# A kernel of ternary products behind a small conditioning: its first small input, one transfer, becomes two

## Chip, cores and metric

The kernel runs on the 8 cores of one Trainium2 chip. Every core works on 4 of the 32 batch rows with the whole of the weights and without talk between the cores. The metric is the device time of one execution in microseconds, that of the slowest core; for several executions their median stands.

## What is computed

The reference, cut to what matters (B = 32, C = 64, T = 512, hidden 2048):

```python
def ternary(w):                                  # groups of 64 along the flattened weight
    wg = w.astype(bfloat16).reshape(-1, 64)
    scale = clip(mean(abs(wg), -1, keepdims=True), 1e-8)
    return (clip(round(wg / scale), -1, 1) * scale).reshape(w.shape)

w = cond_weights[subjects]                       # (B, 64, 64), one of 8 matrices a row
y = einsum('bct,bcd->bdt', x, w) + fside[subjects][:, :, None]
h = square(relu(einsum('bsd,hd->bsh', y, ternary(W_fc))))
hn = h * rsqrt(mean(square(h), -1, keepdims=True) + eps)
out = x + einsum('bsh,dh->bsd', hn, ternary(W_proj))
```

## The kernel before

A core has 256 rows (4 batch rows by 64 channels) of 512 columns, as two tiles of 128 partitions (`MT` = 2). Three kinds of input come in. `small` is one array of 128 rows of 582 words, put together by the host: two columns of subjects for each partition, four of the same subjects for eight partitions (`S_BATCH` on), 64 of `fside` (`S_SIDE` on), and from column 70 (`S_COND`) the conditioning weights, 512 floats. `x` comes as two tiles. `w_all` is the two large weights in 13 chunks, nine of the first product and four of the projection.

The transfers are on two queues. SyncE issues `small` (L259), then the two tiles of x (L261), and at the end the two stores of `out`. GpSimd issues the 13 weight chunks (L270), which turn to bf16 on the way.

The order of every engine is written out by hand, and every engine runs its own list in program order; semaphores tie the lists together. Of VectorE: constants; a wait for `small_in` (L481); `itok_f` (L482), `onehot8` (L483) and two `onehot` (L487), which need the subjects alone; then for each tile `cond_mul` (L493), the conditioning weights times the one-hot row, and `cond_sel` (L497), its sum over the subjects. Behind these stands the stream over the weight chunks: `absolute(c)` (L407) when chunk c is in, `half(c)` (L413) from the group means that PE makes, `shift(c)` (L421), `difference(c)` (L429), and `scale` or `scale_direct` (L437, L444) after ScalarE's `digit(c)` (L292), which turns the difference to -1, 0 or 1.

ScalarE waits for `small_in` too, makes four `bias_rhs` rows (L338) from `fside`, then copies each `cond_sel` into the block-diagonal `cond_w` (L348) and goes on to `digit(0)`. PE runs 14 matmuls on zeros (L689), then `y_product(0)` (L696; it waits for x tile 0 and for `cond_w` of tile 0), `means(0)` (L627), `y_product(1)`, `means(1)`, the bias, and then the products `z` (L643) and the projection (L680) with the means of later chunks between them.

Of the kernel before, what the change touches and what calls it, by code (L numbers as in the profile page):

```python
# [79 lines left out]
def build_adaln_ffn(nc, small, x, w_all, out):  # L80
# [7 lines left out]
    S_BATCH, S_SIDE, S_COND = MT, MT + B, MT + B + C  # L88
    x_tiles = x.rearrange("(m p) t -> p m t", p=P)

    with ExitStack() as ctx:
        def sb(name, shape, dt):
            return ctx.enter_context(nc.sbuf_tensor(name, shape, dt))
# [4 lines left out]
        def sem(name):  # L98
            return ctx.enter_context(nc.semaphore(name))
# [36 lines left out]
        small_sb = sb("small_sb", [P, S_COND + C * N_SUBJ], I32)  # L136
# [22 lines left out]
        w_in = [sem(f"w_in{c}") for c in range(NC)]  # L159
        x_in = [sem(f"x_in{m}") for m in range(MT)]  # L160
        small_in = sem("small_in")
        stored = sem("stored")
        pool_consts = sem("pool_consts")
        dve_consts = sem("dve_consts")
# [84 lines left out]
        def wait_wt_free(eng, c):  # L249

            kind, q, _, _ = CHUNKS[c]
            if kind == "proj" and NQ + q >= W_BUFS:
                eng.wait_ge(z_mm, 4 * (NQ + q - W_BUFS + 1))
# [2 lines left out]

        @block.sync
        def _(sp):
            sp.dma_start(small_sb[:, :], small).then_inc(small_in, 16)  # L259
            for m in range(MT):  # L260
                sp.dma_start(x_sb[:, m, :], x_tiles[:, m, :]).then_inc(x_in[m], 16)  # L261
            for m in range(MT):
                sp.wait_ge(rows_ready, m + 1)
                sp.dma_start(out[m * P:(m + 1) * P, :], x_sb[:, m, :]).then_inc(stored, 16)
            sp.wait_ge(stored, 16 * MT)
# [136 lines left out]
        def _(dve):  # L402
# [85 lines left out]
                                        ALU.is_equal).then_inc(cond_step, 1)  # L488
            shape = [P, C, N_SUBJ]
            cond = small_sb[:, S_COND:].bitcast(F32).rearrange("p (d n) -> p d n", n=N_SUBJ)  # L490
            for m in range(MT):
                dve.wait_ge(cond_step, 3 + m)
                nc.vector.tensor_tensor(cond_mul[:, m, :, :], cond,  # L493
                                        onehot[:, m, :].unsqueeze(1).to_broadcast(shape),
                                        ALU.mult).then_inc(cond_step, 1)
                dve.wait_ge(cond_step, 4 + m)
                nc.vector.tensor_reduce(cond_sel[:, m, :], cond_mul[:, m, :, :], AX.X, ALU.add  # L497
                                        ).then_inc(picked, 1)
# [121 lines left out]
        def _(pe):  # L620
# [10 lines left out]
            def first_product(c, i):  # L631

                _, q, a, _ = CHUNKS[c]
                if i == 0:
                    wait_final(pe, c)
                    if q >= 2:
                        pe.wait_ge(relu_done, q - 1)
                j = a + i
                for t in range(TILES):
                    if c == 0 and t % 2 == 0:  # L640
                        pe.wait_ge(y_lo_ready, t // 2 + 1)
                    for y in (y_hi, y_lo):
                        mm = nc.tensor.matmul(z_ps[:, q % 2, j * ROWS:(j + 1) * ROWS], fc_stationary(q, j, t),  # L643
                                              y[:, t, :], start=(t == 0 and y is y_hi),
                                              stop=(t == TILES - 1 and y is y_lo))
                mm.then_inc(z_mm, 1)
# [22 lines left out]
            def projection(c, j):  # L669

                _, q, _, _ = CHUNKS[c]
                if j == 0:
                    pe.wait_ge(h_lo_ready, q + 1)
                    pe.wait_ge(widened, by_scalar(c))
                if j == tiles_to_widen(c):
                    pe.wait_ge(direct_ready, by_vector(c))
                for m in range(MT):
                    rows = slice(m * P, (m + 1) * P)
                    for h_part in (h_hi, h_lo):
                        mm = nc.tensor.matmul(acc_ps[:, m, :], h_part[:, q, j, rows],  # L680
                                              tiled(final_of(c))[:, j, :],
                                              start=(q == 0 and j == 0 and h_part is h_hi),
                                              stop=(q == NQ - 1 and j == 3 and h_part is h_lo))
                    if q == NQ - 1 and j == 3:
                        mm.then_inc(acc_full, 1)
# [91 lines left out]
def build_program(nc, rows, t, n_subj, c):  # L777
    def arg(name, shape, dt, kind="ExternalInput"):
        return nc.dram_tensor(name, shape, dt, kind=kind).ap()

    build_adaln_ffn(
        nc,
        arg("small", [P, rows // P + rows // c + c + c * n_subj], I32),
        arg("x", [rows, t], F32),
        arg("w_all", [P * NQ * 2 * QUAD], F32),
        arg("out", [rows, t], F32, "ExternalOutput"),
    )
# [55 lines left out]
```

## Time and profile before

| what | us |
|---|---|
| median of 3 runs | 65.39 (65.02 to 65.68) |
| the profiled execution | 64.78 |
| its span, slowest core (core 7) | 63.0 |
| spans of the 8 cores | 62.4 to 63.0 |
| busy on core 7: PE, VectorE, ScalarE | 53.7, 50.4, 43.3 |

The span goes from a core's first instruction to its last; the execution's own time is 1.78 us longer. All later rows are of this one execution. A busy time is the sum over the instructions of an engine, and says nothing on whether another engine waited for it; for that there are the chain that ended last and the idle times, each with what ended it.

### The profile page before, as it was taken

How to read it: one execution, taken by the hardware profiler on the slowest of the kernel's cores; microseconds unless marked ns; L12 is line 12 of the kernel's file. 1: busy time of each engine (PE TensorE's matmuls, PEld its weight loads, DVE VectorE, ACT ScalarE, POOL GpSimd, SP SyncE). 2: the span in 40 equal slices, each digit the busy share in tenths (PEclk: the TensorE clock that was granted, in tenths of full speed). 3: DMA queues.
4: the chain of work that ended last, by engine and by line, in shares of the span. 5: the costliest groups of instructions: out<-in, count | busy, mean ns of one | idle time of the engine just before them, and what ended most of it. 6: DMA issues, size and time to landing. Idle time of an engine off the chain costs nothing.

```text
span 63.0 us, 941 instructions; the slowest of 8 cores (62.4 to 63.0 us)
## 1 busy us (share of the span) xinstructions
PE 53.7 (85%) x326; PEld 41.1 (65%) x326; DVE 50.4 (80%) x100; ACT 43.3 (69%) x49; POOL 9.5 (15%) x23
## 2 busy tenths in 40 slices
PE   2998099898998999989999969999999994999700
PEld 0332098238855999939799748975888893988300
DVE  4418988999999999999999999997499209993440
ACT  5606633900497999999999999999999997600000
POOL 3999970000000000000000000000005000004000
PEclk9999999999999999999999999999999999999998
DMA  0599999999999999999800000000001950000044
GB/s 0 86 285 174 140 176 159 151 174 142 164 152 180 187 169 172 193 169 159 156 16 0 0 0 10 0 0 0 5 0 31 206 96 0 0 0 0 0 165 168
DMA packets 2740, 6.12 MB, mean 97 GB/s; under 512 B 304, under 2 KB 560, under 8 KB 2736
## 3 DMA queue, kind: packets, MB, share of 16 engines
q0 software_dynamic: 2016, 4.72, 47.8%
q1 hardware_dynamic: 720, 1.35, 7.2%
q8 instruction: 2, 0.03, 0.2%
q14 instruction: 2, 0.02, 0.1%
HBM read 9.21 MB, written 0.52 MB: 155 GB/s over the span
## 4 chain that ended last, share of the span: by engine, by line
PE 28%; DVE 25%; issue 15%; DMA 14%; ACT 12%; DVEq 1%; ACTq 0%
PE z_ps L643 10%; DVE w_diff L429 8%; DMA h<-h 7%; PE acc_ps L680 7%; DMA small_sb<-small 7%; PE mean_ps L627 6%; ACT w_tern L292 3%; PE z_ps L696 3%; ACT h L324 3%; ACT wt L299 3%; DVE w_abs L407 3%; DVE w_tern L437 3%; DVE h_lo L461 2%; ACT h L313 2%; DVE wt L444 1%
## 5 line engine op out<-in xcount | busy, mean ns | idle before, releaser
L292 ACT ACTIVATE w_tern<-w_diff 128x1024 int16<-128x1024 bf16 (+2 forms) x13 | 16.3, 1251 | 5.7 <-DVE w_diff L429 5.6
L643 PE MATMUL z_ps<-y_hi,wt 128*128 128x256 f32 x64 | 16.5, 296 | 0.2 <-ACT wt L299 0.2
L643 PE MATMUL z_ps<-y_lo,wt 128*128 128x256 f32 x64 | 15.6, 282 | 0.0
L680 PE MATMUL acc_ps<-wt,h_hi 128*128 128x512 f32 x32 | 13.2, 412 | 1.5 <-DVE wt L444 0.9
L643 PEld LDWEIGHTS z_ps<-y_hi,wt 128*128 128x128 f32 x64 | 12.2, 190 | 1.1 <-ACT wt L299 0.7
L680 PE MATMUL acc_ps<-wt,h_lo 128*128 128x512 f32 x32 | 12.5, 392 | 0.0
L643 PEld LDWEIGHTS z_ps<-y_lo,wt 128*128 128x128 f32 x64 | 12.2, 191 | 0.1
L429 DVE TENSOR_TENSOR w_diff<-w_raw,w_off 128x1024 int16<-128x1024 int16 (+2 forms) x13 | 10.5, 808 | 0.1
L299 ACT CAST wt<-w_tern 128x1024 fp32r<-128x1024 bf16 (+1 forms) x8 | 9.6, 1200 | 0.8 <-DVE w_tern L437 0.7
L627 PE MATMUL mean_ps<-w_abs,block_mean 128*128 128x256 bf16 (+2 forms) x52 | 9.2, 299 | 1.0 <-DVE w_abs L407 0.9
L689 PE MATMUL acc_ps<-warm 128*128 128x512 bf16 x26 | 8.1, 453 | 1.2 <-DVE warm L464 1.2
L444 DVE TENSOR_TENSOR wt<-w_tern,w_half 128x512 fp32r<-128x512 int16 (+1 forms) x9 | 8.3, 922 | 0.0
L680 PEld LDWEIGHTS acc_ps<-wt,h_hi 128*128 128x128 f32 x32 | 6.0, 188 | 3.2 <-DVE wt L444 1.1
L270 POOL DMA_DIRECT2D w_raw<-w_all x13 | 7.2, 559 | 0.8 <-POOLq L820 0.8
L413 DVE TENSOR_SCALAR w_half<-mean_ps 128x256 bf16<-128x256 f32 (+2 forms) x13 | 6.3, 484 | 1.1 <-PE mean_ps L627 0.9
L627 PEld LDWEIGHTS mean_ps<-w_abs,block_mean 128*128 128x128 bf16 x52 | 4.0, 97 | 4.7 <-DVE w_abs L407 3.1
L437 DVE TENSOR_TENSOR w_tern<-w_tern,w_half 128x1024 bf16<-128x1024 int16 (+1 forms) x8 | 6.3, 786 | 1.0 <-ACT w_tern L292 0.9
L680 PEld LDWEIGHTS acc_ps<-wt,h_lo 128*128 128x128 f32 x32 | 6.0, 188 | 1.0
L281 POOL DMA_DIRECT2D h<-h x1 | 0.9, 892 | 38.2 <-ACT h L324 38.2
L407 DVE TENSOR_SCALAR w_abs<-w_raw 128x1024 int16<-128x1024 int16 (+2 forms) x13 | 6.3, 481 | 0.0
L689 PEld LDWEIGHTS acc_ps<-warm 128*128 128x128 bf16 x26 | 2.7, 112 | 4.8 <-issue 2.5
L461 DVE TENSOR_TENSOR h_lo<-h,h_hi 128x1024 fp32r<-128x1024 f32 x4 | 4.9, 1219 | 0.0
(53 smaller groups left out, 52.4 us busy)
## 6 DMA issues: line engine op xcount, KB each, us to landing
w_raw<-w_all POOLq DMA_DIRECT2D x4, 512.0 KB, 21.6
w_raw<-w_all POOLq DMA_DIRECT2D x7, 256.0 KB, 12.9
x_sb<-x SPq DMA_DIRECT2D x2, 256.0 KB, 5.2
h<-h POOLq DMA_DIRECT2D x1, 512.0 KB, 4.6
out<-x_sb SPq DMA_DIRECT2D x2, 256.0 KB, 2.1
small_sb<-small SPq DMA_DIRECT2D x1, 291.0 KB, 4.2
w_raw<-w_all POOLq DMA_DIRECT2D x2, 128.0 KB, 6.5
```

The source lines that it names most:

```text
L270: pool.dma_start(raw(c), w_all[P * first_column(c):P * (first_column(c) + columns(c))] .rearrange("(p n) -> p n", p=P)).then_inc(w_in[c], 16)
L292: nc.scalar.activation(part(w_tern, c).bitcast(I16), part(w_diff, c).bitcast(BF16), ACT.Tanh, scale=DIGIT_SCALE).then_inc(digit_ready, 1)
L299: nc.scalar.copy(final_of(c)[:, 0:n], part(w_tern, c)[:, 0:n]).then_inc(widened, 1)
L407: nc.vector.tensor_scalar(part(w_abs, c).bitcast(I16), raw(c).bitcast(I16), 0x7FFF, None, ALU.bitwise_and).then_inc(abs_ready, 1)
L413: nc.vector.tensor_scalar(w_half[:, c, 0:n], mean_ps[:, 0:n], HALF_FLOOR, None, ALU.max).then_inc(half_ready, 1)
L429: nc.vector.tensor_tensor(tiled(part(w_diff, c)), tiled(raw(c)).bitcast(I16), w_off[:, c % D_BUFS, 0:n].unsqueeze(1).to_broadcast([P, TILE ...
L437: nc.vector.tensor_tensor(t, t.bitcast(I16), half_of(c, n), ALU.mult).then_inc(scaled, 1)
L444: nc.vector.tensor_tensor(tiled(final_of(c))[:, n:, :], digits[:, n:, :], half_of(c, TILES - n), ALU.mult).then_inc(direct_ready, 1)
L627: mm = nc.tensor.matmul(mean_ps[:, 0:n], block_mean[:, :], tiled(part(w_abs, c))[:, t, :], start=(t == 0), stop=(t == TILES - 1))
L643: mm = nc.tensor.matmul(z_ps[:, q % 2, j * ROWS:(j + 1) * ROWS], fc_stationary(q, j, t), y[:, t, :], start=(t == 0 and y is y_hi), stop=(t ...
L680: mm = nc.tensor.matmul(acc_ps[:, m, :], h_part[:, q, j, rows], tiled(final_of(c))[:, j, :], start=(q == 0 and j == 0 and h_part is h_hi), ...
L689: nc.tensor.matmul(warm_ps, warm[:, 0:P], warm[:, :], start=True, stop=True)
```

## The change

The one transfer of `small` becomes two. The first takes columns 0 to 69 (subjects and `fside`, 280 bytes a row) and keeps the semaphore `small_in`. The second takes the 512 columns of the conditioning weights (2048 bytes a row) and has a semaphore of its own, `cond_in`. VectorE waits for `cond_in` ahead of the first `cond_mul`. Nothing else is changed.

```diff
--- before.py
+++ after.py
@@ -159,6 +159,7 @@
         w_in = [sem(f"w_in{c}") for c in range(NC)]
         x_in = [sem(f"x_in{m}") for m in range(MT)]
         small_in = sem("small_in")
+        cond_in = sem("cond_in")
         stored = sem("stored")
         pool_consts = sem("pool_consts")
         dve_consts = sem("dve_consts")
@@ -256,7 +257,8 @@
 
         @block.sync
         def _(sp):
-            sp.dma_start(small_sb[:, :], small).then_inc(small_in, 16)
+            sp.dma_start(small_sb[:, 0:S_COND], small[:, 0:S_COND]).then_inc(small_in, 16)
+            sp.dma_start(small_sb[:, S_COND:], small[:, S_COND:]).then_inc(cond_in, 16)
             for m in range(MT):
                 sp.dma_start(x_sb[:, m, :], x_tiles[:, m, :]).then_inc(x_in[m], 16)
             for m in range(MT):
@@ -488,6 +490,7 @@
                                         ALU.is_equal).then_inc(cond_step, 1)
             shape = [P, C, N_SUBJ]
             cond = small_sb[:, S_COND:].bitcast(F32).rearrange("p (d n) -> p d n", n=N_SUBJ)
+            dve.wait_ge(cond_in, 16)
             for m in range(MT):
                 dve.wait_ge(cond_step, 3 + m)
                 nc.vector.tensor_tensor(cond_mul[:, m, :, :], cond,
```

## Rows read from the trace of the kernel before

**Rows 1.** The page: span, and busy time (share) by engine, core 7

```profile
span 63.0 us, 941 instructions; the slowest of 8 cores (62.4 to 63.0 us)
...
PE 53.7 (85%) x326; PEld 41.1 (65%) x326; DVE 50.4 (80%) x100; ACT 43.3 (69%) x49; POOL 9.5 (15%) x23
```

**Rows 2.** Chain that ended last, core 7: start us, us, what

```profile
0.75 4.19 DMA small_sb<-small
...
4.96 0.17 DVE itok_f L482
...
5.25 0.38 DVE onehot L487 x2
...
5.65 0.70 DVE cond_mul L493
...
7.81 1.13 PE z_ps L696 x8
```

**Rows 3.** Timeline, VectorE, core 7: start us, us, instruction [idle before <- releaser]

```profile
9.64 0.29 DVE L407 TENSOR_SCALAR w_abs<-w_raw 128x512 int16<-128x512 int16 x1
...
38.88 0.69 DVE L407 TENSOR_SCALAR w_abs<-w_raw 128x2048 int16<-128x2048 int16 x1
```

**Rows 4.** Timeline, VectorE, core 0

```profile
3.69 0.17 DVE L482 CAST itok_f<-small_sb 128x2 f32<-128x2 int32 x1 [0.29 <-DMA small_sb<-small]
...
7.85 0.29 DVE L407 TENSOR_SCALAR w_abs<-w_raw 128x512 int16<-128x512 int16 x1 [0.83 <-DMA w_raw<-w_all]
...
9.15 0.29 DVE L407 TENSOR_SCALAR w_abs<-w_raw 128x512 int16<-128x512 int16 x1
...
38.39 0.69 DVE L407 TENSOR_SCALAR w_abs<-w_raw 128x2048 int16<-128x2048 int16 x1
```

**Rows 5.** Timeline, VectorE, core 6

```profile
9.34 0.29 DVE L407 TENSOR_SCALAR w_abs<-w_raw 128x512 int16<-128x512 int16 x1 [0.25 <-DMA w_raw<-w_all]
...
38.60 0.69 DVE L407 TENSOR_SCALAR w_abs<-w_raw 128x2048 int16<-128x2048 int16 x1
```

**Rows 6.** Spans of the cores, with their mean granted TensorE clock

```profile
core 0: 62.7 us, clock 0.990
...
core 4: 62.6 us, clock 1.000
...
core 6: 62.8 us, clock 0.991
core 7: 63.0 us, clock 0.996
```

**Rows 7.** Timeline, VectorE, core 2

```profile
4.91 0.18 DVE L482 CAST itok_f<-small_sb 128x2 f32<-128x2 int32 x1 [1.52 <-DMA small_sb<-small]
```

**Rows 8.** Timeline, PE, core 4, from 7 to 8 us

```profile
7.19 1.05 PE L696 MATMUL z_ps<-cond_w,x_sb 128*128 128x128 f32 x7 [0.50 <-DMA x_sb<-x]
```

**Rows 9.** DMA issues, core 7: times, KB each, median us from issue to landing

```profile
out<-x_sb SPq DMA_DIRECT2D x2, 256.0 KB, 2.1
```

**Rows 10.** SyncE's queue, core 7, 1.5:2.5 and 3.5:4.5 us: packets, MB, engines' share

```profile
q1 hardware_dynamic: 10, 0.02, 21.7%
...
q1 hardware_dynamic: 161, 0.31, 83.8%
```

**Rows 11.** Timeline of issues, SyncE's and GpSimd's queues, core 7

```profile
0.75 0.38 SPq L259 DMA_DIRECT2D small_sb<-small  x1
...
1.18 0.90 SPq L261 DMA_DIRECT2D x_sb<-x  x2
...
1.26 0.71 POOL L270 DMA_DIRECT2D w_raw<-w_all  x1 [0.81 <-POOLq L820]
...
2.33 6.46 POOL L270 DMA_DIRECT2D w_raw<-w_all  x12
```

**Rows 12.** Core 7, issue to landing: both x tiles; weight chunk 1

```profile
DMA to landing us min/median/max: 4.4/5.2/6.1
...
DMA to landing us min/median/max: 6.9/6.9/6.9
```

## The prediction

> **What bounds the kernel now.** I read the spans of the cores first, then the chain that ended last on core 7 (the slowest), then VectorE's timeline on several cores, then the waits and landings of the transfers at the start. The profiled execution took 64.78 us for a span of 63.0 us, so 1.78 us lie outside the span, and I leave those alone. The median of the runs shown, 65.39 us, is 0.61 us above that execution. The sum below is made on the 63.0 us span, and its difference is then put on the median.
>
> Over the whole span PE is busy 85% and VectorE 80% [rows 1], which says little about the first ten microseconds, and those are all that the change touches. The chain of core 7 begins with the transfer of `small_sb`: issued at 0.75, landed at 4.94 us. Then come `itok_f`, the one-hot rows, the first `cond_mul` at 5.65, and the first `y_product` on PE at 7.81 [rows 2]. Between the landing and `cond_mul` lie 0.71 us of work that needs only the subjects, which are 8 bytes a partition of the 2328 that have to land. That is what the change can take out of the chain.
>
> How does a later front reach the end? VectorE runs in program order, and `absolute(1)` (L407) is a good mark, as it lies behind the whole conditioning. On core 7 it starts at 9.64 and `absolute(12)` at 38.88, 29.24 us later [rows 3]. On core 0 the same two stand at 9.15 and 38.39, again 29.24 [rows 4]. On core 6 they stand at 9.34 and 38.60, 29.26 apart [rows 5]. So from 9 us on the cores run alike, only shifted: neither the weight stream nor PE swallows an offset of 0.3 to 0.5 us. The spans say the same: span less `absolute(1)` is 53.4 on core 7, 53.5 on core 6, 53.55 on core 0 [rows 3 to 6]. I therefore count a shift of this mark one for one.
>
> But the cores do not wait for the same thing. On core 7 the subjects land at 4.94, on core 2 as late (first used at 4.91) [rows 2, 7]; I call these two the late cores. On core 0 they are used from 3.69, after a wait of only 0.29, and VectorE then stands idle 0.83 us before `absolute(0)`, for the first weight chunk [rows 2, 4]. On core 6 it is the second chunk, with 0.25 us of waiting at 9.34 [rows 5]. On core 4 it is x: PE begins `y_product(0)` at 7.19 when x lands, after 0.50 us of waiting [rows 8]. The time is that of the slowest core, so a gain on core 7 counts only down to the next one: 62.8 on core 6 [rows 6].
>
> **The change part by part.** *The first transfer.* It is now 128 rows of 280 bytes (35 KB of the 291). Its landing is in no row. Not before 2.85: an output store of 256 KB on this queue takes 2.1 us from issue with nothing else moving [rows 9], and 0.75 + 2.1 = 2.85. Not after 4.94 on core 7, where the larger one lands now. Early packets are slow there: 10 packets in 1.5 to 2.5 us at 21.7% of 16 engines are 0.35 us of engine time each, against 161 in 3.5 to 4.5 us, 0.08 us each [rows 10]. They are of the same size, so at the start it is not bytes that set the pace, and I don't scale the landing by bytes. I take about 4 us, between the ends. To hide all of the 0.71 us it must land before the conditioning weights by that much.
>
> *The conditioning weights* become the second issue of SyncE. The issues stand 0.43 us apart (0.75 and 1.18) [rows 11]. Earliest landing: 4.94, if the bytes in front of it decide, which are unchanged. Latest: the queue carries 128 more packets and 16 more semaphore writes, 144 at 161 per us [rows 10], 0.9 us, so 5.84. I take one issue pitch, 4.94 + 0.43 = 5.37, the row nearest to what is done. Then `cond_mul` starts at 5.39 in place of 5.65: a gain of 0.26 us on core 7. The ends are a gain of 0.69 and a loss of 0.21.
>
> *The moved arithmetic.* `itok_f`, `onehot8` and two `onehot` keep their instructions and run under the flight of the weights. Without that cover they cost the 0.71 us that they cost now, nothing more. ScalarE's `bias_rhs` also starts sooner; it stands ahead of `cond_w` and has no further reader on the path.
>
> *The new wait* on `cond_in` stands just ahead of `cond_mul`, where VectorE already waits for `cond_step`; between the end of `onehot` and `cond_mul` there is 0.02 us now [rows 2]. One more satisfied wait costs 0 to 0.02; I take 0. Queued behind it are both `cond_mul` and `cond_sel`, then `absolute(0)`; ScalarE's `cond_w` and PE's `y_product(0)`, with `means(0)` behind that, wait for them in turn. If the weights land late, all of these slip together.
>
> *The two x transfers* are moved back one issue, 0.43 us; bounds 0 (the queue was full anyway) to the same 0.9 us. On core 7 x0 lands at 1.18 + 4.4 = 5.58 and x1, issued about 0.45 later, at 1.63 + 6.1 = 7.73 [rows 11, 12]; they are read from 7.81 and later [rows 2], so 0.43 is hidden there. On core 4 it isn't: 62.6 + 0.43 = 63.03, just what core 7 has now [rows 6, 8]. I take half a pitch for core 4, since its x0 waited 6.0 us in a queue of unchanged bytes: 62.8. GpSimd's queue issues its first weight chunk at 1.26 and is not moved [rows 11]; its packets share the engines. The output stores wait for `rows_ready` and don't see the change.
>
> *The sum.* Core 7: 63.0 - 0.26 = 62.74. It could not go below 62.6, as its own second weight chunk, issued at 2.33, lands 6.9 us later, at 9.23, against 9.64 for `absolute(1)` [rows 3, 11, 12]. Core 6 is not waiting for the conditioning: 62.8. Core 4: 62.8. The slowest then has 62.8, 0.2 us less than now: 64.58 for this execution, 65.39 - 0.2 = 65.2 us for the median.
>
> The Trainium skill, page "DMA: Bandwidth & Descriptors", section "Rules for kernel authors", speaks against the change: many small transfers should be joined into one large one, as below 64 KB one pays mostly overhead. The new first transfer has 35 KB, so by that rule it buys little and costs nearly what a full one does; the sum by it is that of the second or third case below, 65.4 to 65.9, against 65.2 by the rows alone.
>
> **The ways it could go.**
>
> *A, the gain of the late cores, cut off by the others* (as summed): 65.2 us. For it: the 0.71 us stand on the chain of core 7. Against it: both transfers must land as taken. Chance 0.45.
>
> *B, no change, the split doesn't do what it says*: the small transfer lands no sooner than the large one did (4.94), because the first packets cost time by their number. `cond_mul` then starts at 4.94 + 0.71 = 5.65, as now. For it: equal packets at 0.35 and 0.08 us [rows 10]. Against it: on core 0 the same transfer is in by 3.69 [rows 4], so the start isn't slow everywhere. Time 65.4. Chance 0.25.
>
> *C, slower, x is late*: the 144 additional packets push x back by up to 0.9 us. On the core that already waits for x, `y_product(0)` goes from 7.19 to 8.09 and 62.6 becomes 63.5, 0.5 above the slowest now: 65.9. It decides from 0.4 us of delay on (63.0 less 62.6); between, core 7 with weights at 5.84 would give +0.2, 65.6. For it: core 4's wait [rows 8] and the 0.43 that is certain at issue. Against it: x has over 1 us of room on core 7. The rule of the Trainium skill named above is on this side. Chance 0.2.
>
> *D, more gain*: the weights land at 4.94 after all, and with fewer x packets in the way the weight chunks come some 0.3 us sooner too, so that core 6 moves with the rest: -0.4, 65.0. Chance 0.1.
>
> **How the numbers follow.** The prediction is A, 65.2 us. The runs before lie from 65.02 to 65.68, 0.3 to either side of their median; with that around the cases, 64.8 to 65.8 leaves out the low part of D and the top of C, not over 2 in 10. A alone would be 64.9 to 65.5. One per cent is 0.65 us, about what a measurement of this kernel can tell from no change. Faster by more needs D with a lucky set of runs (a third of 0.1) and some of A: 0.06. Slower by more needs the top of C and an unlucky set: 0.06. Within 1%: 0.88.
>
> **What would show it.** In the profile after: on the late cores `itok_f` before 4.3 us, and the first `cond_mul` near 5.4 in place of 5.65, with a wait on the second transfer just before it. SyncE issues at 0.75, 1.18, 1.61, 2.05. `absolute(1)` of the late cores near 9.4 and its distance to `absolute(12)` still 29.2. More cores that wait for weight chunks or x before `absolute(1)`. B is right if `itok_f` is as late as now on the late cores, C if `y_product(0)` is released by x on more cores and later. I am wrong altogether if the distance of 29.2 changes, for then a shift of the front isn't passed on.

## The result, and the profile after

The changed kernel takes 66.97 us (median of 6, 66.63 to 69.9) against 65.48 us (median of 6, 65.02 to 65.79) for the kernel before. Ratios here and below are of undisturbed runs alone, or of all where none was undisturbed; this one is 1.0212, 95% interval 1.0141 to 1.0283, which on 65.39 us is 66.8. The prediction was 65.2 us, with 64.8 to 65.8 around it. The change makes the kernel about 2% slower, for which the prediction had a chance of 0.06. Three of the seven executions on record took 69.7 to 69.95 us, with core 5 or 6 at a clock of 0.914 to 0.925; the kernel before, in the 53 executions whose cores are on record, never took more than 66.51 us and never had a clock below 0.965. No trace of the three is on record, so why is not shown.

The profiled execution took 66.63 us. First its page: the span, the busy time by engine, and the DMA issues (KB each, median us from issue to landing).

```profile
span 64.8 us, 943 instructions; the slowest of 8 cores (63.2 to 64.8 us)
...
PE 54.9 (85%) x326; PEld 41.5 (64%) x326; DVE 50.5 (78%) x100; ACT 43.6 (67%) x49; POOL 9.5 (15%) x23
...
x_sb<-x SPq DMA_DIRECT2D x2, 256.0 KB, 6.4
...
small_sb<-small SPq DMA_DIRECT2D x1, 256.0 KB, 4.0
...
small_sb<-small SPq DMA_DIRECT2D x1, 35.0 KB, 1.9
```

The 35 KB land 1.9 us after issue and the conditioning weights 4.0 us. But x takes 6.4 us in the median, against 5.2 before [rows 12]. The engines' busy times are nearly as in [rows 1]; only PE has 1.2 us more, on core 5 here.

The issues of SyncE on core 7, start and duration:

```profile
0.75 0.38 SPq L260 DMA_DIRECT2D small_sb<-small  x1
1.18 0.42 SPq L261 DMA_DIRECT2D small_sb<-small  x1
...
1.65 0.89 SPq L263 DMA_DIRECT2D x_sb<-x  x2
```

They stand within 0.06 us of where the prediction put them. Before, x was issued from 1.18, ahead of GpSimd's first weight load at 1.26 [rows 11]; now it is issued from 1.65, behind it.

VectorE on core 7, the core on which the change was meant to work (rows as in [rows 3]):

```profile
3.99 0.69 DVE L496 TENSOR_TENSOR cond_mul<-small_sb,onehot 128x512 f32<-128x512 f32 x1
...
9.70 0.29 DVE L409 TENSOR_SCALAR w_abs<-w_raw 128x512 int16<-128x512 int16 x1
...
39.07 0.68 DVE L409 TENSOR_SCALAR w_abs<-w_raw 128x2048 int16<-128x2048 int16 x1
```

The first `cond_mul` starts 1.66 us earlier (5.65 before, [rows 2]), and yet `absolute(1)` is later, 9.70 against 9.64 [rows 3]. Where the gain went is best seen on core 4. First PE, then VectorE, each with the idle time ahead and what ended it:

```profile
8.10 1.16 PE L699 MATMUL z_ps<-cond_w,x_sb 128*128 128x128 f32 x8 [2.02 <-DMA x_sb<-x]
9.10 0.39 PE L630 MATMUL mean_ps<-w_abs,block_mean 128*128 128x128 bf16 x4
```

```profile
9.52 0.29 DVE L415 TENSOR_SCALAR w_half<-mean_ps 128x128 bf16<-128x128 f32 x1 [1.27 <-PE mean_ps L630]
...
9.96 0.28 DVE L409 TENSOR_SCALAR w_abs<-w_raw 128x512 int16<-128x512 int16 x1
```

PE stands idle 2.02 us for x tile 0, `means(0)` is behind `y_product(0)` in PE's list, `half(0)` waits 1.27 us for the means, and `absolute(1)` is behind `half(0)`. Before, the same product started at 7.19 [rows 8]. The product was released by x on one core of eight before, on seven of eight now. Tile 0 of x now lands at 7.3 to 8.3 us, 7.80 in the mean of the eight cores; before it landed at 4.4 to 7.2, 5.34 in the mean. That is 2.46 us later, for an issue 0.47 us later. `absolute(1)` moved from 9.29 to 9.95 in the mean, 0.66 us. (A second profile of the kernel before, told below, has 4.72 and 9.60, so single profiles differ by 0.6 and 0.3 us with nothing changed.)

A second input is late as well. `absolute(1)` needs weight chunk 1, issued at 2.33 as before; it lands at 9.66 in the mean of the cores, and landed at 9.04 (9.17 in the second profile). Core 0 has x tile 0 at 7.29, and yet the chain that ended last there runs through this chunk:

```profile
2.33 7.74 DMA w_raw<-w_all
...
10.10 0.30 DVE w_abs L409
```

On cores 0, 1, 3, 5 and 7 `absolute(1)` starts 0.02 to 0.03 us after the chunk is in (before, on cores 1, 3, 4 and 6). On core 7 the chunk is in at 9.68. With that landing core 7 could have won nothing over its 9.64, however early x had come.

The spans of the cores with their granted clock:

```profile
core 0: 64.1 us, clock 0.967
core 1: 63.4 us, clock 1.000
...
core 3: 64.1 us, clock 0.973
...
core 5: 64.8 us, clock 1.000
core 6: 63.4 us, clock 0.994
```

On cores 1, 4, 6 and 7 the distance from `absolute(1)` to `absolute(12)` is still 29.23 to 29.37 us, and their spans go up to 63.4. The other four lose more behind the mark. Core 5, which sets the time, in VectorE's timeline:

```profile
3.31 0.17 DVE L484 CAST itok_f<-small_sb 128x2 f32<-128x2 int32 x1
...
5.24 0.69 DVE L496 TENSOR_TENSOR cond_mul<-small_sb,onehot 128x512 f32<-128x512 f32 x1 [1.35 <-DMA small_sb<-small]
...
9.90 0.29 DVE L409 TENSOR_SCALAR w_abs<-w_raw 128x512 int16<-128x512 int16 x1
...
18.66 0.43 DVE L409 TENSOR_SCALAR w_abs<-w_raw 128x1024 int16<-128x1024 int16 x1 [0.70 <-DMA w_raw<-w_all]
...
26.42 0.69 DVE L409 TENSOR_SCALAR w_abs<-w_raw 128x2048 int16<-128x2048 int16 x1 [0.64 <-DMA w_raw<-w_all]
...
40.78 0.68 DVE L409 TENSOR_SCALAR w_abs<-w_raw 128x2048 int16<-128x2048 int16 x1
```

It waits for two later weight chunks, 0.70 and 0.64 us, and its distance is 30.88. Core 2 loses 0.7 us in the same way. The chain that ended last on core 5 accordingly no longer begins with `small_sb`, as [rows 2] did, but runs along GpSimd's weight loads, to a still later chunk that is in at 30.07:

```profile
2.43 4.77 POOL w_raw L272 x9
7.21 22.86 DMA w_raw<-w_all
```

On cores 0 and 3 it is TensorE. Core 0 by stretches (busy time of PE, PEld, VectorE, ScalarE and GpSimd, then granted clock, DMA share, GB/s):

```profile
10.00:12.00 2.00, 1.55 (x9) 0.98 (x10) 1.69 (x5) 1.09 (x2) 0.00 (x0) 1.00 0.84 126
12.00:14.00 2.00, 2.00 (x7) 0.75 (x7) 1.47 (x5) 1.15 (x3) 0.00 (x0) 0.51 0.99 159
...
16.00:18.00 2.00, 1.96 (x18) 1.73 (x16) 1.73 (x6) 0.20 (x1) 0.00 (x0) 1.00 1.12 193
```

From 12 to 14 us the clock is at its lower level, 1.2 GHz, and PE, busy throughout, gets through 7 matmuls, in 10 to 12 us through 9 in 1.55 us (not all of one kind). The step from `absolute(2)` to `absolute(4)` took 4.38 us on this core and 4.51 on core 3, against 3.66 on the cores at full clock. What these two cores have and the other six have not is a second wait of PE ahead of `means(1)`, for `absolute(1)` and with it for chunk 1, 0.54 us on core 0 and 0.37 on core 3. Core 0:

```profile
10.45 0.40 PE L630 MATMUL mean_ps<-w_abs,block_mean 128*128 128x128 bf16 x4 [0.54 <-DVE w_abs L409]
```

So the 1.8 us of span (63.0 to 64.8) are: 0.26 us at the mark (9.90 on core 5, 9.64 on the slowest core before), 1.64 behind it (30.88 against 29.24), and a rest of 0.1 the other way, mostly from rounding. Without the losses behind the mark the slowest cores would have 63.4, which is 0.4 us more than before.

### The profile page after: what moved, and what is told of

Its sections match the earlier page's. It is cut to its first block, busy times and chain, and to the rows that moved or that the text cites. A ratio compares the mean times of both kernels' runs of the same rounds, so it can differ in the third digit from the quotient of the medians.

```text
span 64.8 us, 943 instructions; the slowest of 8 cores (63.2 to 64.8 us)
## 1 busy us (share of the span) xinstructions
PE 54.9 (85%) x326; PEld 41.5 (64%) x326; DVE 50.5 (78%) x100; ACT 43.6 (67%) x49; POOL 9.5 (15%) x23
## 3 DMA queue, kind: packets, MB, share of 16 engines
q0 software_dynamic: 2016, 4.72, 47.0%
## 4 chain that ended last, share of the span: by engine, by line
DMA 42%; DVE 14%; issue 12%; POOL 9%; PE 9%; ACT 8%; DVEq 1%; POOLq 0%
DMA w_raw<-w_all 35%; POOL w_raw L272 8%; DMA h<-h 7%; PE acc_ps L683 7%; DVE w_diff L431 5%; ACT h L326 3%; ACT w_tern L294 3%; DVE w_tern L439 2%; DVE h_lo L463 2%; ACT h L315 2%; DVE w_half L415 1%; PE gram_ps L656 1%; DVE wt L446 1%; DVE x_sb L619 1%; DVEq L91 1%
## 5 line engine op out<-in xcount | busy, mean ns | idle before, releaser
L692 PE MATMUL acc_ps<-warm 128*128 128x512 bf16 x26 | 9.4, 514 | 1.2 <-DVE warm L466 1.2
```

Source lines behind the costliest of these rows:

```text
L692: nc.tensor.matmul(warm_ps, warm[:, 0:P], warm[:, :], start=True, stop=True)
```

## The experiments

Three theories of why x is late. **P**: the third place on SyncE's queue is slow whatever it carries. **W**: the split pays for its own issue and its own packets (0.4 to 0.9 us). **S**: what is issued ahead of the first weight load flows first, what is issued behind it takes turns with the weights. Edits are to the changed kernel unless "to the kernel before" is said.

**Which transfer is third.** x tile 0 goes second, the conditioning weights third:

```diff
             sp.dma_start(small_sb[:, 0:S_COND], ...).then_inc(small_in, 16)
+            sp.dma_start(x_sb[:, 0, :], x_tiles[:, 0, :]).then_inc(x_in[0], 16)
             sp.dma_start(small_sb[:, S_COND:], ...).then_inc(cond_in, 16)
```

> The changed kernel with x tile 0 issued second and the conditioning weights third. Theory P (place): what stands third on SyncE's queue lands at 7 to 8.3 us whatever it carries. Then x0 lands at 4 to 5.3, the conditioning weights only at 7 to 8.3, the first cond_mul starts there instead of at 4.0 to 5.3, and the time is 68 to 69.5 us. Theory W (own work): a transfer is later by the issue pitch and packets ahead of it only, 0.4 to 0.9 us. Then the conditioning weights land at 5 to 6 and the time is 65.3 to 66.

71.46 us (70.14 to 72.0), ratio 1.0953 (1.0832 to 1.1074), more than P had named; in the profile seven of eight cores have a clock of 0.975 or lower. Now x is early (4.80 in the mean) and the conditioning weights are late, on VectorE of core 4:

```profile
8.35 0.69 DVE L496 TENSOR_TENSOR cond_mul<-small_sb,onehot 128x512 f32<-128x512 f32 x1 [4.47 <-DMA small_sb<-small]
```

On the cores the first `cond_mul` starts at 6.95 to 8.35. Whatever is third is late. W, which prices the place at under a microsecond, has no room for this; P and S both do.

**An additional issue with hardly a packet.** To the kernel before, one row of 280 bytes that nothing reads, issued first:

```diff
+            sp.dma_start(row_sb[:, :], small[0:1, 0:S_COND]).then_inc(row_in, 16)
             sp.dma_start(small_sb[:, :], small).then_inc(small_in, 16)
```

> The kernel before with one row of 280 bytes, read by nobody, issued ahead of the whole small. It adds a place and an issue, but hardly a packet. Theory P: x0, now third, lands at 7 to 8.3 us in place of 4.4 to 7.2, y_product(0) waits for it on most cores, 66.3 to 67 us. Theory W by packets: nothing but the issue pitch of 0.43 us on small and x, 65.5 to 65.9 us.

66.24 us, ratio 1.0114 (1.0019 to 1.0208), just below P's range. x tile 0 is third again and lands at 7.05 to 8.05, 7.53 in the mean; PE on core 3:

```profile
8.10 1.16 PE L700 MATMUL z_ps<-cond_w,x_sb 128*128 128x128 f32 x8 [2.38 <-DMA x_sb<-x]
```

So 2.2 of the 2.46 us come without the 128 small packets. It is not the packets; P and S both allow it, as x is issued at 1.55 here, again behind the weight load at 1.26.

**The small transfer on another queue.** ScalarE issues the subjects; SyncE issues the conditioning weights first and x second:

```diff
-            sp.dma_start(small_sb[:, 0:S_COND], ...).then_inc(small_in, 16)
             sp.dma_start(small_sb[:, S_COND:], ...).then_inc(cond_in, 16)
...
+            act.dma_start(small_sb[:, 0:S_COND], ...).then_inc(small_in, 16)
             act.wait_ge(dve_consts, 2)
```

> The changed kernel with the first transfer (subjects and fside) issued by ScalarE on its own queue; SyncE has the conditioning weights, x0 and x1 as its first three. Theory P, by queue: x0 is second again and lands at 4.4 to 6 us, the subjects still land before 3.5, 64.8 to 65.3 us. Place counted over both queues: x0 at 7 to 8.3, 66.5 to 67. Theory W: the packets are all there, x0 lands 0.4 to 0.9 later than before, 65.4 to 65.9.

65.40 us (64.8 to 68.23), ratio 1.0030 (0.9984 to 1.0076). x lands at 4.87 in the mean, as early as before. All parts of the change are there, packets, semaphore and wait, and by the ratio nothing is lost. Nothing is won either, as the subjects come only with the weights, on VectorE of core 1:

```profile
4.03 0.17 DVE L484 CAST itok_f<-small_sb 128x2 f32<-128x2 int32 x1 [0.65 <-DMA small_sb<-small]
```

**x as one transfer.** To the kernel before:

```diff
-            for m in range(MT):
-                sp.dma_start(x_sb[:, m, :], x_tiles[:, m, :]).then_inc(x_in[m], 16)
+            sp.dma_start(x_sb[:, :, :], x_tiles).then_inc(x_in[0], 16)
```

> The kernel before with x as one transfer of both tiles, second on SyncE's queue; there is no third. Theory P: all of x lands at 5 to 6.5 us, ahead of need on most cores, 65.0 to 65.5 us. Theory W, or sharing with the weight queue: x ends when its last packet did before, at 7.5 to 8.3, y_product(0) waits for all of it, 65.9 to 66.6 us.

Ratio 1.0086 (1.0003 to 1.0168); the median of all ten executions is 67.30 us against 65.22, and in the longest, 71.23 us, core 6 has a clock of 0.902. All of x is in at 5.9 to 7.9 us, across what P (5 to 6.5) and sharing (7.5 to 8.3) had named: tile 1 gains a microsecond (7.87 before), tile 0 loses 1.6. `absolute(0)` waits 0.4 to 1.1 us for the first weight chunk on four cores, 0.2 to 0.8 on five cores before. That chunk lands at 7.74 in the mean, against 7.52 and 8.15 in the two profiles of the kernel before, so that the weights pay for it, as S would have it, is not shown.

**The weights out of the way.** GpSimd's first load waits for the subjects:

```diff
-            load(0)
             nc.gpsimd.iota(...)
             nc.gpsimd.iota(...)
-            for c in range(1, NC):
+            pool.wait_ge(small_in, 16)
+            for c in range(NC):
                 load(c)
```

> The changed kernel with GpSimd's 13 weight loads begun only when the subjects are in (about 2.7 us in place of 1.3), behind its two iotas. The time will be longer, since the weights are later; what is asked is when x0, third on SyncE's queue, flows. Theory S (sharing): the third transfer is slow because it takes turns with the weight queue. Then x0 follows the conditioning weights at full rate, with no empty stretch at 3.5 to 4.5 us, and lands at 4.5 to 6 us. Theory P (place by itself): the empty stretch is still there and x0 lands at 7 to 8.3 us.

66.25 us, a single execution. x tile 0, third as in the changed kernel, lands at 6.40 in the mean in place of 7.80, above S's 4.5 to 6 and below P's 7 to 8.3. SyncE's queue (`q1`; `q0` is GpSimd's) has the DMA engines for itself; core 7, 4.5 to 5.5 us (packets, MB, share of the engines, a packet counted where it starts), where GpSimd's queue has no row:

```profile
q1 hardware_dynamic: 204, 0.36, 100.3%
```

So about 1.4 of the 2.46 us go with the weight queue. The other 1.06 (6.40 against 5.34; 1.7 against the 4.72 of the second profile) stay with the third place: 0.47 is the later issue, 0.6 or more I can't assign. On core 1 no packet of either queue starts from 3.2 to 4.0 us, with the weights held back too, so S's reading of that stretch failed. Now the first chunk is late: `absolute(0)` starts at 8.0 to 8.7, and `absolute(1)` stands at 9.75 in the mean against 9.95, less than profiles of one kernel differ by.

**x behind the first load, without a split.** To the kernel before; SyncE holds x back until GpSimd's first constant, which follows its first load. x tile 0 stays second on its queue and is issued at 2.37:

```diff
             sp.dma_start(small_sb[:, :], small).then_inc(small_in, 16)
+            sp.wait_ge(pool_consts, 1)
             for m in range(MT):
```

> The kernel before (small in one transfer) with SyncE waiting for GpSimd's first iota, which stands behind the first weight load, ahead of its two x issues: x0 is still second on its queue, without any transfer more, but issued at about 2.35 in place of 1.18 us, behind the first weight chunk. Theory S (behind the weights it takes turns): x0 at 7 to 8.3 us as in the changed kernel, y_product(0) waits for it, 66.2 to 67.2 us. Theory P (only the third place is slow) or W (own delay): x0 is later by the 1.2 us of the issue, 5 to 6.6 us on most cores, 65.2 to 65.8 us.

70.48 us (70.29 to 70.81) against 65.07, a factor of 1.083 of the medians of all runs and far above S's 66.2 to 67.2; in the profile the cores at a clock of 1.000 (3, 4 and 7) have spans of 62.4 to 64.4, and the others 0.974 or less. Tile 0 lands at 6.8 to 9.1, 8.24 in the mean: 2.9 us later, of which the issue makes 1.2. Here it took 5.9 us from issue on average, 4.2 in the kernel before. SyncE's and GpSimd's queues on core 5, from 2 to 3, 3 to 4, 4 to 6 and 6 to 8 us:

```profile
q1 hardware_dynamic: 70, 0.16, 66.5%
...
q0 software_dynamic: 125, 0.12, 74.4%
q1 hardware_dynamic: 72, 0.13, 35.9%
...
q1 hardware_dynamic: 46, 0.09, 57.8%
q0 software_dynamic: 20, 0.01, 5.3%
...
q1 hardware_dynamic: 122, 0.23, 36.3%
q0 software_dynamic: 116, 0.12, 62.4%
```

The first transfer's 144 packets are through by 4 us. From 4 to 6 us only 46 packets of SyncE and 20 of GpSimd start, though x has been on its queue since 2.4; from 6 to 8 us both move, 122 against 116. This is what tells S from P: the place on the queue is the second, and x is late all the same. The thin stretch before they share is no part of S. It also shows what a PE that waits can cost; core 5, columns as above:

```profile
12.00:16.00 4.00, 4.00 (x16) 3.01 (x15) 1.74 (x6) 0.85 (x2) 0.00 (x0) 0.50 1.09 173
...
20.00:24.00 4.00, 3.91 (x28) 2.97 (x27) 3.13 (x10) 1.53 (x2) 0.00 (x0) 0.93 0.99 158
```

At the lower clock PE gets through 16 matmuls in 4 us, at nearly the full one through 28 (not all of one kind). This core's span is 68.8.

**The first load a little later.** GpSimd makes its two iotas first, so that its first load is issued at 1.39 in place of 1.26; the same was done to the kernel before. That was meant to restore the order, and does not: x is issued at 1.65, still behind the load.

```diff
-            load(0)
             nc.gpsimd.iota(...)
             nc.gpsimd.iota(...)
-            for c in range(1, NC):
+            for c in range(NC):
                 load(c)
```

> The changed kernel with GpSimd's two iotas ahead of its first weight load, which so begins about 0.5 us later, behind the issue of x0. Theory S (what is issued ahead of the first weight chunk flows at full rate, what is issued behind it takes turns with the weights): x0 is ahead again and lands at 4.5 to 6.3 us, y_product(0) no longer waits for it on most cores, absolute(1) of the slowest core at 9.2 to 9.6, 64.5 to 65.4 us. Theory P (third place on SyncE's queue): x0 at 7 to 8.3, 66.3 to 67.2 us.

> The kernel before with the same two iotas ahead of the first weight load. Theory S: now x1, third on SyncE's queue, is ahead of the weights too and lands at 5 to 6.8 us in place of 7.5 to 8.3, with the first weight chunk up to 0.5 us later; 64.9 to 65.8 us. Theory P: x1 stays at 7.5 to 8.3; 65.2 to 65.8 us. The landing tells them apart, not the time.

With the split: ratio 1.0182 (1.012 to 1.0245); x tile 0 at 7.22 in the mean, on core 4 still 8.69, not the 4.5 to 6.3 that I had named for S but in P's range, as is the median of 66.41. Without it: 1.0084 (1.0054 to 1.0114), where x tile 1 comes a little sooner (7.61 against 7.87) and `absolute(0)` waits 1.0 to 1.6 us for the first chunk on four cores. Next, the two constants (`minus_half`, `ones_sq`) go ahead of the first load too, which is then issued at 1.44, 0.2 us ahead of x and not behind it:

```diff
             nc.gpsimd.memset(minus_half[:, :], -0.5).then_inc(pool_consts, 1)
             nc.gpsimd.memset(ones_sq[:, :], 1.0).then_inc(pool_consts, 1)
+            for c in range(NC):
+                load(c)
```

> The changed kernel with GpSimd's two iotas and two memsets ahead of its first weight load, so that this is issued about 0.4 us later than in the changed kernel, one issue pitch of SyncE: x0 and the first weight chunk stand to each other as in the kernel before. Theory S: x0 lands at 5 to 7 us on all eight cores and absolute(1) follows the first weight chunks, 65.3 to 66.0 us. If the additional transfer costs by itself: 66.2 to 67 us with x0 in time.

66.31 us, ratio 1.0170 (1.0105 to 1.0235), what I had named for an additional transfer that costs by itself. x tile 0 lands at 6.84 in the mean, a microsecond sooner than in the changed kernel. Neither this run nor iota_first tests S as meant, but with x third its landing follows the lead that the first load has on it: 6.84 for a lead of 0.2 us, 7.22 for 0.25, 7.53 for 0.3 (one_row_first), 7.80 for 0.39, and 6.40 with the load 1.2 us behind x (weights_late). But on core 5 the conditioning weights are late now, in VectorE's timeline:

```profile
6.11 0.69 DVE L495 TENSOR_TENSOR cond_mul<-small_sb,onehot 128x512 f32<-128x512 f32 x1 [2.73 <-DMA small_sb<-small]
...
11.21 0.29 DVE L408 TENSOR_SCALAR w_abs<-w_raw 128x512 int16<-128x512 int16 x1
```

Elsewhere it is the second chunk, and three cores have distances of 30.35 to 30.53 behind the mark. The mean of `absolute(1)` is 9.77; before it was 9.29, and 9.60 in the second profile. What x gains, other inputs take back.

**The clock.** Six more matmuls on zeros ahead of `y_product(0)`, once in the changed kernel, once on top of the edit just told:

```diff
-            idle(14)
+            idle(20)
             y_product(0)
```

> The changed kernel with 20 matmuls on zeros ahead of y_product(0) in place of 14, so that PE is busy to about 7.3 us while it waits for x0. If PE's idle time in front of y_product(0) is what lowers the granted clock on some cores, no core shows a clock under 0.985 and the time falls to 65.9 to 66.4 us. If the clock has another cause, 66.6 to 67.2 us with two or three cores still at 0.96 to 0.975.

> consts_first with 20 matmuls on zeros in place of 14 ahead of y_product(0). If the granted clock still costs something there: 0.2 to 0.6 us under consts_first. If not: the same within 0.3 us.

In the changed kernel: 66.28 us, in the range that I had named for a clock that matters, and no execution near 70 us. In all four every core has a clock of 0.988 or more. The ratio, though, is 1.0178 (1.0116 to 1.0239), hardly under the 1.0212 of the changed kernel without its longest executions. So some 2% are lost with the clock kept; x lands at 8.07 in the mean. With the constants first: ratio 1.0064 (1.0007 to 1.012), the best of the variants with the subjects in front on SyncE's queue, and still not faster than before; but the median of all ten executions is 66.21 us against 65.26, and in four of the ten a core has a clock of 0.970 or lower. The traced one is among them, with core 3 at 0.969 after a wait of 0.58 us ahead of `means(1)`; core 1 waits 0.47 us there and keeps 0.991. So six more matmuls do not keep the clock in every execution, and a wait at that place does not always lose it.

**More queues.** ScalarE issues both x tiles in the changed kernel; in the kernel before it issues x tile 1 alone:

```diff
+            for m in range(MT):
+                act.dma_start(x_sb[:, m, :], x_tiles[:, m, :]).then_inc(x_in[m], 16)
             act.wait_ge(dve_consts, 2)
```

> The changed kernel with both x tiles issued by ScalarE: SyncE's queue has two transfers, ScalarE's two, none is third. Theory P by queue: x0 lands by 4.5 to 6 and x1 by 6 to 7, the first weight chunk somewhat later; 64.7 to 65.5 us. If what counts is the total of transfers ahead of the weights: x at 7 to 8.3, 66.5 to 67.2.

> The kernel before with x tile 1, its third transfer, issued by ScalarE. Theory P by queue: x1 lands at 5 to 6.5 us in place of 7.5 to 8.3; small and x0 share the engines with it and land up to 0.5 later; 65.0 to 65.6 us. If the gain of x1 is spent on a later small: 65.6 to 66.2.

Ratios 1.0839 (1.074 to 1.0938) and 1.0773 (1.0664 to 1.0882), with medians of 70.56 and 70.25 us above everything that I had named. In the first the conditioning weights land together with x tile 1, and `cond_mul` starts at 6.2 to 7.6. In the second the cores part: four have spans of 62.2 to 62.7, as good as any, and four 65.4 to 68.8, one of each kind in each neighbouring pair; `small` takes 5.3 to 6.4 us from issue on the slow ones, 3.5 to 4.1 on the others. The Trainium skill, page "DMA: Bandwidth & Descriptors", section "Rules for kernel authors", says that spreading transfers over several engines brings no bandwidth, as all run on the same 16 DMA engines. Neither run gains, which agrees; what makes them slower is not tested, but five cores of the first and the four long ones of the second have a clock of 0.974 or lower.

**The kernel before once more**, unchanged, for what varies by itself:

> The kernel before, unchanged, for a second profile. If the waits for later weight chunks (0.6 to 0.7 us on two cores of the changed kernel) come from the change, the distance from absolute(1) to absolute(12) is 29.2 to 29.4 us on all eight cores, as in the first profile. If they come with any execution, some core shows 29.8 or more. 64.8 to 65.8 us.

66.03 us, a single execution. Seven cores have spans of 62.6 to 63.1. On core 2, at 64.2, the first weight chunk was late and `absolute(1)` at 10.94. x tile 0 landed at 4.72 in the mean and `absolute(1)` stood at 9.60. All distances are 29.23 to 29.4 but one: core 6 has 29.66, as it waits 0.34 us for chunk 3. So the kernel before can also lose a microsecond to a late chunk ahead of the mark, and a little to one behind it, though in its two profiles no core loses as much there as cores 2 and 5 do after. It is not the change alone: in the profile of subjects_act, with x early, cores 3, 6 and 7 wait 1.64, 0.92 and 1.30 us for chunk 9.

## Why the prediction was wrong

**The step that failed** is "The two x transfers are moved back one issue, 0.43 us; bounds 0 (the queue was full anyway) to the same 0.9 us". The issue did move by 0.47, but the landing moved by 2.46 us. I priced the delay by what the split itself adds to the queue, its issue and its packets; [rows 11] had in it what I did not use, that x's issue at 1.18 stood ahead of the weight load at 1.26 and that 1.65 would stand behind it. That the load's packets share the engines I said and gave no price. About 1.4 us went away when the weights were held back (weights_late), and about 1.06 stayed with the third place; with 4.72 and 5.34 for the landing in two profiles of the kernel before, both shares are good to some 0.6 us. The upper bound of 0.9 was thus about right for what it looked at, and left the larger part out. A second term failed beside it: the floor of core 7, its chunk 1 in at 9.23, was taken as fixed, and the chunk came at 9.68.

SyncE's and GpSimd's queues on core 7 after the change show the same, 2.5 to 3.5, 3.5 to 4.5, 4.5 to 5.5 and 5.5 to 6.5 us, in that order:

```profile
q1 hardware_dynamic: 127, 0.24, 71.5%
q0 software_dynamic: 8, 0.01, 64.9%
...
q0 software_dynamic: 3, 0.00, 1.8%
q1 hardware_dynamic: 6, 0.00, 1.3%
...
q0 software_dynamic: 76, 0.08, 53.3%
q1 hardware_dynamic: 36, 0.07, 27.8%
...
q1 hardware_dynamic: 130, 0.24, 74.9%
q0 software_dynamic: 53, 0.04, 26.1%
```

The subjects and the conditioning weights go through, then next to nothing starts for a microsecond, and then x starts with 36 packets beside 76 of the weights. The 8 packets of the weights in the first stretch, at 64.9% of 16 engines, are 1.3 us each by my estimate, and so last into the second. Before, SyncE's queue moved 161 packets in 3.5 to 4.5 us [rows 10]. The room on core 7 that I counted on, x being read from 7.81 only, was there, and the delay went past it: x lands at 7.65, and with the conditioning 1.66 us sooner that is what PE waits for, before `absolute(1)` waits for chunk 1.

**The other steps.** The first transfer lands 1.8 to 2.0 us after issue, at 2.5 to 2.7, where I took about 4 from early packets of 0.35 us each; 155 packets moved between 1.5 and 2.5 us, so the ten of [rows 10] were no measure of the rate. It came in below my lower bound of 2.85, from the store of 256 KB [rows 9], which was the nearer row all the same. The rule of the Trainium skill that the prediction names, "DMA: Bandwidth & Descriptors", "Rules for kernel authors", that below 64 KB one pays mostly overhead, agrees on the landing, 1.9 us for 35 KB against 2.1 for 256; the loss in time, though, is not that overhead, as subjects_act has the same transfer and loses nothing that can be measured.

The conditioning weights were to arrive at 5.37 on core 7; they did at 3.97. In the mean of the cores the first `cond_mul` went from 4.83 to 4.71 only, as others became late (5.33 on core 6, 4.31 before). The moved arithmetic and the added wait cost nothing, as taken. That the other cores stand close behind core 7 on other inputs was right, and so was x on core 4.

The rule that a shift of the mark goes one for one to the end held on four cores of eight. On the others the distance grew to 29.96 to 30.88, the sign that the prediction had named for being wrong altogether. Two causes are seen, the lower clock and later weight chunks; I had foreseen neither.

**The rivals.** C named the right place, x on the core that waits for it, and its span of 63.5 is near what the cores with nothing else wrong show (63.4). Even its 8.09 for `y_product(0)` on core 4 came out, as 8.10. But that is luck: it named the wrong cause (144 packets), x was 2.46 us later in the mean where it had 0.9, and it had no price for what follows behind the mark, another 1.3 us. Its 65.9 was therefore too low. B fell with the first landing, D with x.

**What stays open**: why on several cores almost no packet starts for 0.7 to 1 us between 3.2 and 5.7 us, before the change (13 packets in 0.8 us on core 1), after it (none on cores 0, 3 and 7) and with the weights held back; why the third place costs 0.6 us or more even without weights beside it; why chunk 1 and later chunks are late on some cores of some variants, so that how much of the 1.6 us behind the mark on core 5 is due to the change can't be said; and why only some of the cores with a waiting PE lose the clock. That by the ratio consts_first gained from idle(20) and the changed kernel hardly did is not explained either. So that x is late because of what was put in front of it is shown; how the loss of 2% is made up of x, chunks and clock is seen on single cores of one profile only.

## What to carry to other kernels

Where several queues load at the start, write down all issues of all queues in order of time before moving one, and see which transfer of another queue it passes: 0.47 us of issue became 2.46 us of landing here. A transfer put in front helps only if what it pushes back has room by that measure, not by its own bytes. And where PE, VectorE and the weight stream wait for five inputs that all land within a few microseconds, a faster first one moves the wait to the next: none of the variants beat the kernel before.

## What was not expected of the hardware

- An early transfer of 35 KB landed in 1.8 to 2.0 us from issue on all eight cores; one of 256 KB right behind it took 2.8 to 4.1 us, mostly a microsecond apart within a pair of neighbouring cores (2.8 and 4.0, 3.9 and 2.8 on cores 0 to 3). In the second profile of the kernel before only one pair, cores 4 and 5, is that far apart (2.9 and 4.3).
- The Trainium skill, page "DMA: Bandwidth & Descriptors", section "Queues, rings and completion order", says that an engine goes round between the queues for which it has work, a packet at a time. From 4.5 us on, the rows of core 7 have both queues moving, which fits; that they change at every packet no row shows. From 2.5 to 3.5 us they have 127 packets against 8, with the weight load issued at 1.27; which of the two starts late, and why, no run here shows.
- How long PE waited ahead of `y_product(0)` did not tell which core loses its clock: core 0 was at the 1.2 GHz level from 12 us on after a wait of 0.98 us there and one of 0.54 ahead of `means(1)`, while core 6 with a single wait of 2.25 us kept a mean of 0.994. Six more matmuls on zeros kept all cores at 0.988 or above in the four executions of warm_more, and not in four of the ten of consts_first_warm.
